# Mode mixing on 64x64 tiles, with the spectrum stored once and the head's loads and copies rearranged

## The chip, the cores and the metric

One core of one Trainium2 chip runs the whole program. The metric is device time in microseconds, from the first to the last instruction; smaller is better. TensorE is called PE in the rows, its weight loads PEld, VectorE DVE, ScalarE ACT, GpSimd POOL, SyncE SP. All arithmetic is in float32, and the trace shows each float32 matmul of the program as two pairs of a weight load and a matmul (two records of each kind).

## The reference

Thirty-two 64x64 images pass through four layers of a Fourier neural operator of width 32, then through an attention and a small transformer block. One layer, which is what the change touches, is:

```python
h_ft = jnp.fft.rfft2(h)
w_c = spec_wr[i] + 1j * spec_wi[i]
out_modes = jnp.einsum('bixy,ioxy->boxy', h_ft[:, :, :mx, :my], w_c)
spec = jnp.fft.irfft2(out_modes, s=(H, W))
conv = lax.conv_general_dilated(h, conv_w[i], (1, 1), 'SAME', dimension_numbers=dn)
conv = conv + conv_b[i][None, :, None, None]
h = leaky(spec + conv)
```

Only 16 x 16 modes are kept. The `einsum` is the mode mixing: for every one of the 256 modes a complex 32x32 matrix takes the 32 input channels to 32 output channels, for all 32 images.

## The kernel before

The images are handled as 16 pairs (`PAIRS`), and `T = 16*l + p` counts pair p of layer l. The DFTs are matmuls: `rows_forward` and `columns_forward` go to the spectrum, `mix(l)` multiplies it by the weights of layer l, `columns_back` and `spectral` go back and add into the same PSUM banks as the convolution. Each pair has its own forward and back steps, but `mix(l)` needs the spectrum of all 16 pairs and stands once per layer, at the layer's boundary.

`spec` holds the spectrum: partitions 0 to 63 carry real and imaginary parts of one half of the modes (`ql` = 0), partitions 64 to 127 the other half (`ql` = 1). There are 128 groups (`GROUPS`); a group n is a pair of modes, one in either partition half. In the free dimension `spec` has two slots of 32 images per group: the lower partitions fill slot 0 and the upper ones slot 1, and the other quarter-blocks are zeros, which POOL writes once at the start. So one matmul of all 128 rows, with the weights `wspec[:, n]` (128 rows x 64 columns) and 64 moving columns, mixes two modes at once without adding them together. `mix(l)` is four chunks `c` of 32 such matmuls, alternating between the two 64-column halves of the array (`half`). After each chunk DVE turns the result (`turn_modes`, L1355); chunk c may start when chunk c-2 has been turned, and `columns_back` waits for all four.

The real-part weights of the imaginary rows have to be negated: on ACT (`quarter(c, 1)`, L1216) and DVE (`quarter(c, 0)`, L1468) for layer 0, and piece by piece on DVE in the background of the layer before for the others (`negate`).

The head of the program gets the first layer's spectrum without going through the pairs: eight `SERIES` are transformed and `project` expands them, in 16 steps n of four matmuls of 256 columns each. Steps go round four PSUM banks; ACT copies the even steps into `spec` (L1211), DVE the odd ones (L1463), each step in two copies of 64 partitions. Then ACT and DVE wait for all 16 pieces of layer 0's weights (`s_first`), negate four quarters each, and PE waits chunk by chunk for both (L1216, L1468) before `mix(0)` (L630). SP issues the loads of the head in this order: series, DFT tables and constants, the second series, the two fixed parts of `xcol` (48 partitions each), `load_columns(0)` (48 partitions), the 16 weight pieces (L404), `load_columns(1)`. `convolve_first(0, 0)`, after `columns_back(0)`, is the first that reads `xcol`.

Of the kernel before, what the change touches and what calls it, by code (L numbers as in the profile page):

```python
# [13 lines left out]
B, H, W = 32, 64, 64  # L14
C = 32
# [27 lines left out]
def dft_constants():  # L43
# [20 lines left out]
    for qh in range(2):  # L64
        for kbh in range(2):
            for cg in range(2):
                for ql in range(2):
                    k1 = 4 * (2 * kbh + cg) + 2 * qh + ql
                    for il in range(2):
                        for at in range(2):  # L70
                            a = th * k1 * (4 * i16 + 2 * il + (at ^ (i16 >= 8)))
                            for fb in range(2):
                                iy[:, 0, fb, qh, kbh, cg, ql, il, 0, fb, :, at] = np.cos(a)
                                iy[:, 1, fb, qh, kbh, cg, ql, il, 0, fb, :, at] = -np.sin(a)
                                iy[:, 0, fb, qh, kbh, cg, ql, il, 1, fb, :, at] = np.sin(a)
                                iy[:, 1, fb, qh, kbh, cg, ql, il, 1, fb, :, at] = np.cos(a)
    for c in range(4):
# [13 lines left out]
def build(nc, ser_d, xcol_d, fixed_d, dft_d, fold_w_d, fold_p_d, proj_d, spec_d, conv_d, convb_d,  # L91
# [4 lines left out]
    with ExitStack() as ctx:  # L96
# [30 lines left out]
        ft = sb("ft", [128, 2 * MODES, C])  # L127
        spec = sb("spec", [128, GROUPS, 2, B])
        wspec = sb("wspec", [128, GROUPS, 2, C])
# [21 lines left out]
        s_bias = sem("s_bias")  # L151
        s_first = sem("s_first")
        s_zero = sem("s_zero")
        s_zspec = sem("s_zspec")
        s_fold = sem("s_fold")
# [16 lines left out]
        s_spec_dve = sem("s_spec_dve")  # L172
        s_w = sem("s_w")
        s_neg = sem("s_neg")
# [42 lines left out]
        resid = flat(xt, "p i c -> p (i c)")[:, 1024:1536].rearrange("p (b s) -> p b s", b=16)  # L217
        lq = flat(spec, "p g r b -> p (g r b)").rearrange("p (b h e s) -> p b h e s", b=B, h=2, e=NE)
        kr = flat(wspec, "p g r c -> p (g r c)").rearrange("p (b n t) -> p b n t", b=B, n=NH)
# [127 lines left out]
        def quarter(c, ql):  # L347

            return wspec[64 * ql + 32:64 * ql + 64].rearrange("p (k c n) a o -> p k c n a o", c=4, n=4)[:, :, c, :, 0, :]

        def spectrum_part(copy, X, q, ri, *how):

            p, qh, ql = X % PAIRS, q // 2, q % 2
            g = 64 * ql + 32 * ri
            return copy(spec[g:g + 32, 64 * qh:64 * qh + 64, ql, 2 * p:2 * p + 2].rearrange("p (y x) b -> p y b x", x=MODES),  # L355
                        columned(X + 2)[32 * q:32 * q + 32].rearrange("p (y r b x) -> p r y b x", y=4, r=2, b=2)[:, ri],
                        *how)
# [35 lines left out]
        def _(sp):  # L393
# [8 lines left out]
            def load_weights(l, q):  # L402
                n = GROUPS // PIECES
                sp.dma_start(wspec[:, n * q:n * q + n], spec_d[l, :, n * q:n * q + n]).then_inc(s_w if l > 0 else s_first, 16)  # L404

# [3 lines left out]
            def load_halo(T):  # L409
# [12 lines left out]
                for h in range(2):  # L422
                    to, of = TOP + n * h, n * h
                    for f in range(4):
                        g = 32 * (f ^ 2 * h)
                        sp.dma_start(halo[32 * f:32 * f + 32, k, 1, to:to + n],
                                     x_d[p, g:g + 32, of:of + n]).then_inc(s_side[k], 16)

            for k in range(2):
                sp.dma_start(xcol[XCOL:96, k], fixed_d).then_inc(s_xcol[k], 16)  # L430
            load_columns(0)
            for q in range(PIECES):
                load_weights(0, q)
            load_columns(1)
# [54 lines left out]
        def _(pool):  # L489
            nc.gpsimd.memset(spec[0:64, :, 1, :], 0.0).then_inc(s_zspec, 1)  # L490
            nc.gpsimd.memset(spec[64:128, :, 0, :], 0.0).then_inc(s_zspec, 1)
            pool.wait_ge(s_zspec, 2)
            nc.gpsimd.memset(halo[:, :, :, 0:TOP], 0.0).then_inc(s_zero, 1)
# [65 lines left out]
        def _(pe):  # L559
# [55 lines left out]
            def mix(l):  # L615
# [5 lines left out]
                for c in range(4):  # L621
                    pe.wait_ge(s_neg, c + 1 if l == 0 else 4 + NEGATED * l)
                    if l == 0:
                        pe.wait_ge(s_neg_act, c + 1)
                    reached(pe, s_zt, 4 * l + c - 1 if c >= 2 else 0)
                    for fb in range(2):
                        for k1 in range(8):
                            for half in range(2):
                                n = k1 * MODES + 4 * c + 2 * fb + half
                                z = mm(psum[64 * half:64 * half + 64, 6 - 2 * (c % 2) + fb, 64 * k1:64 * k1 + 64],  # L630
                                       wspec[:, n].rearrange("p a o -> p (a o)"),
                                       spec[:, n].rearrange("p a b -> p (a b)"), start=True, stop=True)
                    z.then_inc(s_mix, 1)
# [272 lines left out]
            for e in range(2):  # L906
                pe.wait_ge(s_free[e], SERIES)
            pe.wait_ge(s_zspec, 2)
            mix(0)
# [197 lines left out]
        def _(act):  # L1107
# [98 lines left out]
            for n in range(0, 2 * SERIES, 2):  # L1206
                b = n // 2
                act.wait_ge(s_mode, n + 1)
                for ql in range(2):
                    g = slice(64 * ql, 64 * ql + 64)  # L1210
                    z = copy(spec[g, 0:64, ql, b:B:SERIES].rearrange("p k a -> p a k"),  # L1211
                             psum[g, 4 + n % 4, 0:256].rearrange("p (a k) -> p a k", a=4), ACT.Identity)
                z.then_inc(s_free[0], 1)
            act.wait_ge(s_first, 16 * PIECES)
            for c in range(4):
                copy(quarter(c, 1), quarter(c, 1), ACT.Identity, scale=-1.0).then_inc(s_neg_act, 1)  # L1216
            act.wait_ge(s_bias, 16)
# [101 lines left out]
        def _(dve):  # L1319
# [23 lines left out]
            def negate(l, *pieces):  # L1343

                for piece in pieces:
                    c, ql = piece // 2, piece % 2
                    dve.wait_ge(s_w, 16 * PIECES * (l - 1) + 4 * PIECES * (c + 1))
                    half = wspec[64 * ql + 32:64 * ql + 64, 32 * c:32 * c + 32, 0, :]
# [109 lines left out]
            for n in range(1, 2 * SERIES, 2):  # L1458
                b = n // 2
                dve.wait_ge(s_mode, n + 1)  # L1460
                for ql in range(2):
                    g = slice(64 * ql, 64 * ql + 64)
                    z = vec.tensor_copy(spec[g, 64:128, ql, b:B:SERIES].rearrange("p k a -> p a k"),  # L1463
                                        psum[g, 4 + n % 4, 0:256].rearrange("p (a k) -> p a k", a=4))
                z.then_inc(s_free[1], 1)
            dve.wait_ge(s_first, 16 * PIECES)
            for c in range(4):
                vec.tensor_scalar(quarter(c, 0), quarter(c, 0), -1.0, None, ALU.mult).then_inc(s_neg, 1)  # L1468
            for l in range(NL):
# [246 lines left out]
def tower_inputs(t):  # L1716
# [77 lines left out]
    wi = np.asarray(t["L0_tok_spec_wi"]).swapaxes(3, 4).reshape(NL, C, C, MODES, 4, 2, 2).transpose(0, 6, 1, 5, 4, 3, 2)  # L1794
    spec = np.empty((NL, 2, 2, C, 2, 4, MODES, 2, C), np.float32)
    spec[:, :, 0, ..., 0, :], spec[:, :, 0, ..., 1, :] = wr, wi
# [40 lines left out]
```

## Time and profile before

| | |
|---|---|
| runs | 1099.62, 1101.33, 1104.21 us (median 1101.33) |
| profiled execution | its span is 1103.3 us; no other time of it is given, and nothing is known to lie around the span |
| PE | 1035.3 us busy, 94% |
| PE weight loads | 553.7 us, 50% |
| DVE | 597.0 us, 54% |
| ACT | 457.9 us, 42% |
| POOL | 162.8 us, 15% |

The shares are averages over the span. PE is busy nearly always outside the first 45 us and the last part, so what counts for the time is what PE does one after the other, and the few places where it waits.

### The profile page before, as it was taken

The numbers are of one execution on the slowest core, as the hardware profiler recorded it, in microseconds if no ns is written. First come the engines' busy times: TensorE is split into PE (matmuls) and PEld (weight loads), VectorE is DVE, ScalarE is ACT, GpSimd is POOL, SyncE is SP. The second block draws the span as 40 slices with busy tenths as digits, with TensorE's granted clock in tenths as the row PEclk, the third lists the DMA queues.
The fourth block names the chain that finished last, engine by engine and source line by source line (L and its number), as shares of the span: only waits on it lengthen the run. The fifth ranks groups of instructions, "written<-read, shape, count | busy, mean of one in ns | idle before, by whom it ended". The sixth has DMA issues, their size and how long they took to land.

```text
span 1103.3 us, 49166 instructions
## 1 busy us (share of the span) xinstructions
PE 1035.3 (94%) x22676; PEld 553.7 (50%) x22676; DVE 597.0 (54%) x632; ACT 457.9 (42%) x895; POOL 162.8 (15%) x312
## 2 busy tenths in 40 slices
PE   5899999899999999899999999899999999999985
PEld 2555555555455445555555554634443434466653
DVE  5577888655555556655556666311221333277754
ACT  3345655323334334223334443233444343556525
POOL 2022212011111111011111111111212112121100
PEclk9899999999999999999999999999999999999999
DMA  9288888479888888589889888477776555100000
GB/s 321 50 206 204 207 187 222 141 206 264 250 253 260 241 225 232 161 215 263 256 258 272 253 228 238 129 172 184 187 179 141 135 131 118 33 7 2 1 2 20
DMA packets 67005, 194.50 MB, mean 176 GB/s; under 512 B 22288, under 2 KB 24848, under 8 KB 59536
## 3 DMA queue, kind: packets, MB, share of 16 engines
q1 hardware_dynamic: 54512, 138.38, 46.6%
q0 software_dynamic: 12288, 52.97, 17.8%
q8 instruction: 179, 2.93, 1.2%
q14 instruction: 26, 0.21, 0.1%
HBM read 138.32 MB, written 52.95 MB: 173 GB/s over the span
## 4 chain that ended last, share of the span: by engine, by line
PE 85%; DVE 6%; issue 4%; ACT 2%; SPq 2%; DMA 1%; DVEq 0%; ACTq 0%
PE psum L687 16%; PE psum L673 15%; PE psum L719 12%; PE psum L701 7%; PE psum L658 5%; PE psum L645 5%; PE psum L591 4%; PE psum L578 4%; PE psum L630 2%; PE psum L735 2%; PE psum L743 1%; SPq L404 1%; DMA wspec<-in_spec 1%; DVE wspec L1430 1%; DVE vt L1362 1%
## 5 line engine op out<-in xcount | busy, mean ns | idle before, releaser
L1145 ACT ACTIVATE x_now<-psum,conv_bias 128x512 f32<-128x512 f32 x256 | 156.7, 687 | 377.9 <-PE psum L701 289.7
L1362 DVE STREAM_TRANSPOSE vt<-psum 128x1024 f32<-128x1024 f32 x64 | 126.0, 1969 | 172.1 <-PE psum L645 172.1
L1333 DVE STREAM_TRANSPOSE xt<-x_now 128x1024 f32<-128x1024 f32 x100 | 199.3, 2031 | 15.5 <-ACT x_now L1145 9.0
L1339 DVE STREAM_TRANSPOSE ft<-psum 128x1024 f32<-128x1024 f32 x50 | 100.8, 2017 | 190.7 <-PE psum L578 190.7
L687 PE MATMUL psum<-halo,conv 64*32 64x512 f32 x3072 | 188.9, 593 | 5.3 <-issue 5.2
L673 PE MATMUL psum<-halo,conv 128*128 128x512 f32 x384 | 182.3, 609 | 1.0 <-ACT x_now L1145 0.7
L515 POOL DMA_DIRECT2D activations<-x_now x192 | 94.4, 492 | 599.7 <-PE psum L687 408.4
L355 ACT ACTIVATE spec<-psum 32x128 f32<-32x128 f32 x372 | 143.5, 386 | 71.2 <-PE psum L591 67.3
L719 PEld LDWEIGHTS psum<-dft,vt 64*64 64x64 f32 x8192 | 130.0, 135 | 74.1 <-issue 72.8
L719 PE MATMUL psum<-dft,vt 64*64 64x64 f32 x8192 | 145.3, 221 | 0.8 <-issue 0.8
L673 PEld LDWEIGHTS psum<-halo,conv 128*128 128x128 f32 x384 | 67.3, 188 | 88.9 <-issue 80.1
L687 PEld LDWEIGHTS psum<-halo,conv 64*32 64x32 f32 x3072 | 54.3, 106 | 93.5 <-issue 89.5
L701 PE MATMUL psum<-halo,conv 64*32 64x512 f32 x1536 | 98.9, 592 | 0.8 <-issue 0.7
L645 PE MATMUL psum<-zt,dft 64*32 64x256 f32 x2048 | 74.7, 378 | 2.9 <-DVE vt L1362 1.5
L578 PE MATMUL psum<-xt,dft 64*32 64x512 f32 x800 | 63.4, 603 | 13.6 <-DVE xt L1333 10.9
L658 PE MATMUL psum<-xcol,conv 96*128 96x512 f32 x128 | 67.2, 630 | 0.4 <-ACT x_now L1145 0.4
L591 PEld LDWEIGHTS psum<-dft,ft 128*32 128x32 f32 x3200 | 48.2, 110 | 36.4 <-DVE ft L1339 22.7
L591 PE MATMUL psum<-dft,ft 128*32 128x64 f32 x3200 | 57.2, 222 | 7.3 <-DVE ft L1339 4.8
L645 PEld LDWEIGHTS psum<-zt,dft 64*32 64x32 f32 x2048 | 44.7, 106 | 35.1 <-issue 23.0
L522 POOL DMA_DIRECT2D tower_out<-ft x64 | 31.8, 504 | 201.9 <-ACT ft L1159 185.0
L701 PEld LDWEIGHTS psum<-halo,conv 64*32 64x32 f32 x1536 | 32.7, 106 | 44.7 <-issue 41.3
L1152 ACT ACTIVATE xt<-psum,q1b 128x512 f32<-128x512 f32 x64 | 38.6, 686 | 28.7 <-PE psum L735 28.7
(172 smaller groups left out, 796.5 us busy)
## 6 DMA issues: line engine op xcount, KB each, us to landing
halo<-activations SPq DMA_DIRECT2D x768, 132.0 KB, 3.4
activations<-x_now POOLq DMA_DIRECT2D x192, 264.0 KB, 4.1
wspec<-in_spec SPq DMA_DIRECT2D x64, 256.0 KB, 5.5
xcol<-in_xcol SPq DMA_DIRECT2D x16, 384.0 KB, 5.3
x_now<-in_ser SPq DMA_DIRECT2D x2, 1024.0 KB, 7.0
spec<-in_onehot SPq DMA_DIRECT2D x8, 256.0 KB, 5.4
wspec<-in_causal SPq DMA_DIRECT2D x8, 256.0 KB, 6.0
tower_out<-ft POOLq DMA_DIRECT2D x64, 8.0 KB, 3.5
```

What stands on the lines that cost most here:

```text
L355: return copy(spec[g:g + 32, 64 * qh:64 * qh + 64, ql, 2 * p:2 * p + 2].rearrange("p (y x) b -> p y b x", x=MODES), columned(X + 2)[32 * q ...
L578: z = mm(rowed[g:g + 32, f, :], ex[64 * f:64 * f + 64, :], xt[64 * f:64 * f + 64, at:at + 16, :], start=True, stop=True)
L591: z = mm(columned(n)[g:g + 32, 64 * kyb:64 * kyb + 64], ft[:, k0, :], ey[:, ri, :], start=(ri == 0), stop=(ri == 1))
L645: z = mm(backed[g:g + 32, cg, 256 * ri:256 * ri + 256], iy[64 * cg:64 * cg + 64, m, 32 * h:32 * h + 32], zt[64 * cg:64 * cg + 64, :, 2 * p ...
L658: mm(acc[u], conv0[:, u // 2, :], xcol[0:96, k, HALF * u:HALF * u + HALF], start=True, stop=False, skip_group_check=True)
L673: mm(acc[u], centre[l - 1][:, u // 2, :], window(T, 0, None, u, 0, 0), start=True, stop=False, skip_group_check=True)
L687: z = mm(acc[u][g:g + 32, :], weight[64 * f:64 * f + 64, s, :], window(T, 0, f, u, di, dj), start=False, stop=False, skip_group_check=True)
L701: z = mm(acc[u][g:g + 32, :], edge_x[l - 1][64 * f:64 * f + 64, h, r, :], window(T, 1, f, u, 0, -1 if s == 0 else 1), start=False, stop=p > 0,
L719: z = mm(acc[u][64 * s:64 * s + 64, at:at + 64], vt[64 * il:64 * il + 64, k, 4 * u + ih].rearrange("p r o -> p (r o)"), ix[64 * il:64 * il ...
L1145: copy(x_now[:, k, 16 * u:16 * u + 16, 0:G], acc[u].rearrange("p (i j) -> p i j", j=G), ACT.Prelu, bias=conv_bias[:, l:l + 1], alpha=SLOPE ...
L1333: vec.transpose(xt[:, 32 * m:32 * m + 32, :], src).then_inc(s_xt, 1)
L1362: vec.transpose(vt[:, k].rearrange("p h r o -> p (h r) o").rearrange("p y o -> p o y"), backed.rearrange("p a b -> p (a b)").rearrange("p ...
```

## The change

The zero blocks go. `spec` has one slot of 32 images per group, and the mixing of a group becomes two matmuls of 64 rows, 64 columns and 32 moving columns, one for each partition half. The result lands in another order, which the constants `iy` and the weights' layout on the host follow. POOL's two memsets of `spec` go with the zeros. The copies of the head take 128 partitions at once instead of twice 64. The weights are laid out so that quarter `c` is 32 adjoining groups; each quarter has a semaphore of its own, and the negation of a quarter waits for its four pieces only. SP issues the 16 weight pieces ahead of the two fixed parts of `xcol` and `load_columns(0)`.

```diff
-        spec = sb("spec", [128, GROUPS, 2, B])
+        spec_area = sb("spec", [128, 2 * GROUPS * B])
+        spec = spec_area[:, 0:GROUPS * B].rearrange("p (g b) -> p g b", b=B)
-        s_w = sem("s_w")
+        s_w = [sem("s_w0"), sem("s_w1"), sem("s_w2"), sem("s_w3")]
...
         def quarter(c, ql):
-            return wspec[64 * ql + 32:64 * ql + 64].rearrange("p (k c n) a o -> p k c n a o", c=4, n=4)[:, :, c, :, 0, :]
+            return wspec[64 * ql + 32:64 * ql + 64, 32 * c:32 * c + 32, 0, :]
...
-            return copy(spec[g:g + 32, 64 * qh:64 * qh + 64, ql, 2 * p:2 * p + 2].rearrange("p (y x) b -> p y b x", x=MODES),
+            return copy(spec[g:g + 32, 64 * qh:64 * qh + 64, 2 * p:2 * p + 2].rearrange("p (y x) b -> p y b x", x=MODES),
...
+            for q in range(PIECES):
+                load_weights(0, q)
             for k in range(2):
                 sp.dma_start(xcol[XCOL:96, k], fixed_d).then_inc(s_xcol[k], 16)
             load_columns(0)
-            for q in range(PIECES):
-                load_weights(0, q)
             load_columns(1)
...
-            nc.gpsimd.memset(spec[0:64, :, 1, :], 0.0).then_inc(s_zspec, 1)
-            nc.gpsimd.memset(spec[64:128, :, 0, :], 0.0).then_inc(s_zspec, 1)
-            pool.wait_ge(s_zspec, 2)
...
-                    pe.wait_ge(s_neg, c + 1 if l == 0 else 4 + NEGATED * l)
+                    pe.wait_ge(s_neg, c + 1 if l == 0 else 4 + NEGATED * (l - 1) + 2 * c + 2)
...
                             for half in range(2):
-                                n = k1 * MODES + 4 * c + 2 * fb + half
-                                z = mm(psum[64 * half:64 * half + 64, 6 - 2 * (c % 2) + fb, 64 * k1:64 * k1 + 64],
-                                       wspec[:, n].rearrange("p a o -> p (a o)"),
-                                       spec[:, n].rearrange("p a b -> p (a b)"), start=True, stop=True)
+                                k2, at = 2 * fb + half, 256 * fb + 32 * k1
+                                for ql in range(2):
+                                    g = slice(64 * ql, 64 * ql + 64)
+                                    z = mm(psum[64 * half:64 * half + 64, 6 - 2 * (c % 2) + ql, at:at + 32],
+                                           wspec[g, 32 * c + 4 * k1 + k2].rearrange("p a o -> p (a o)"),
+                                           spec[g, k1 * MODES + 4 * c + k2, :], start=True, stop=True)
...
                 act.wait_ge(s_mode, n + 1)
-                for ql in range(2):
-                    g = slice(64 * ql, 64 * ql + 64)
-                    z = copy(spec[g, 0:64, ql, b:B:SERIES].rearrange("p k a -> p a k"),
-                             psum[g, 4 + n % 4, 0:256].rearrange("p (a k) -> p a k", a=4), ACT.Identity)
-                z.then_inc(s_free[0], 1)
-            act.wait_ge(s_first, 16 * PIECES)
+                copy(spec[:, 0:64, b:B:SERIES].rearrange("p k a -> p a k"),
+                     psum[:, 4 + n % 4, 0:256].rearrange("p (a k) -> p a k", a=4), ACT.Identity).then_inc(s_free[0], 1)
             for c in range(4):
+                act.wait_ge(s_w[c], 4 * PIECES)
                 copy(quarter(c, 1), quarter(c, 1), ACT.Identity, scale=-1.0).then_inc(s_neg_act, 1)
...
                     c, ql = piece // 2, piece % 2
-                    dve.wait_ge(s_w, 16 * PIECES * (l - 1) + 4 * PIECES * (c + 1))
+                    dve.wait_ge(s_w[c], 4 * PIECES * (l + 1))
```

The DVE copies and negations of the head change as those of ACT do. The order of PE's work stays; only the mixing has other instructions. These are the rows of PE's program at the boundary into layer 1, before:

```order
L591 MATMUL psum<-dft,ft 32x64 x31
L630 MATMUL psum<-spec,wspec 64x64 [waits s_spec_dve,s_neg,s_spec,s_spec_act]
L630 MATMUL psum<-spec,wspec 64x64 x31
L630 MATMUL psum<-spec,wspec 64x64 [waits s_neg]
L630 MATMUL psum<-spec,wspec 64x64 x31
L630 MATMUL psum<-spec,wspec 64x64 [waits s_zt,s_neg]
```

And the same place after the change (line numbers are those of the changed file):

```order
L587 MATMUL psum<-dft,ft 32x64 x31
L628 MATMUL psum<-spec,wspec 64x32 [waits s_spec_dve,s_neg,s_spec,s_spec_act]
L628 MATMUL psum<-spec,wspec 64x32 x63
L628 MATMUL psum<-spec,wspec 64x32 [waits s_neg]
L628 MATMUL psum<-spec,wspec 64x32 x63
L628 MATMUL psum<-spec,wspec 64x32 [waits s_zt,s_neg]
```

A chunk has 64 matmuls of 32 columns where it had 32 of 64 columns; the waits stand where they stood. On SP, the loads of the head from the second series on, before:

```order
L395 DMA x_now<-in_ser 128x2048
L430 DMA xcol<-in_fixed 48x2048 x2
L407 DMA xcol<-in_xcol 48x2048
L404 DMA wspec<-in_spec 128x512 x16
L407 DMA xcol<-in_xcol 48x2048
```

And after:

```order
L394 DMA x_now<-in_ser 128x2048
L403 DMA wspec<-in_spec 128x512 x16
L431 DMA xcol<-in_fixed 48x2048 x2
L406 DMA xcol<-in_xcol 48x2048 x2
L434 DMA conv_bias<-in_convb 128x4
```

The three loads of 48 partitions have moved behind the sixteen weight pieces. On ACT, from the head's copies to the first eviction, after the change (before, eight pairs of copies `spec<-psum 64x4x64` stood in place of the first row, and one wait for `s_first` ahead of the four negations):

```order
L1206 ACTIVATE spec<-psum 128x4x64 [waits s_mode] x8
L1210 ACTIVATE wspec<-wspec 32x32x32 [waits s_w0]
L1210 ACTIVATE wspec<-wspec 32x32x32 [waits s_w1]
L1210 ACTIVATE wspec<-wspec 32x32x32 [waits s_w2]
L1210 ACTIVATE wspec<-wspec 32x32x32 [waits s_w3]
L1142 ACTIVATE x_now<-psum,conv_bias 128x16x32 [waits s_xt,s_acc,s_bias]
```

Eight copies have gone from ACT, and each negation has a wait of its own; DVE's program is changed in the same way.

## Rows read from the trace of the kernel before

**Rows 1.** The page: its first line, and the engines' busy time.

```profile
span 1103.3 us, 49166 instructions
...
PE 1035.3 (94%) x22676; PEld 553.7 (50%) x22676; DVE 597.0 (54%) x632; ACT 457.9 (42%) x895; POOL 162.8 (15%) x312
```

**Rows 2.** Timeline of PE's matmuls in the head: start, duration, engine, line, work.

```profile
19.92 4.37 PE L611 MATMUL psum<-series,proj 128*32 128x256 f32 x56 [0.55 <-ACT series L1114]
...
33.00 10.28 PE L630 MATMUL psum<-spec,wspec 128*64 128x64 f32 x256 [2.83 <-ACT wspec L1216]
44.62 1.10 PE L645 MATMUL psum<-zt,dft 64*32 64x256 f32 x32 [1.34 <-DVE zt L1355]
```

**Rows 3.** Timeline of all engines in the head: ACT, DVE and PE's weight loads.

```profile
21.07 10.16 ACT L1211 ACTIVATE spec<-psum 64x256 f32<-64x256 f32 x16 [1.20 <-PE psum L611]
...
21.20 0.20 PEld L611 LDWEIGHTS psum<-series,proj 128*32 128x32 f32 x4 [0.23 <-issue]
...
21.62 1.02 PEld L611 LDWEIGHTS psum<-series,proj 128*32 128x32 f32 x20 [0.23 <-issue]
...
21.92 10.02 DVE L1463 COPY spec<-psum 64x256 f32<-64x256 f32 x16 [4.16 <-PE psum L611]
...
31.80 3.88 ACT L1216 ACTIVATE wspec<-wspec 32x1024 f32<-32x1024 f32 x4 [0.58 <-DMA wspec<-in_spec]
31.96 2.49 DVE L1468 TENSOR_SCALAR wspec<-wspec 32x1024 f32<-32x1024 f32 x4
```

**Rows 4.** Busy time by stretch of the head; last columns clock, DMA share, GB/s.

```profile
core 0: us, PE busy (x) PEld busy (x) DVE busy (x) ACT busy (x) POOL busy (x), PEclk, DMA share, GB/s
9.00:11.00 2.00, 2.00 (x19) 0.64 (x4) 0.47 (x1) 0.00 (x0) 0.00 (x0) 1.00 1.05 401
11.00:16.00 5.00, 3.18 (x87) 1.90 (x85) 3.75 (x4) 0.94 (x5) 0.33 (x1) 1.00 1.01 205
...
18.00:27.00 9.00, 7.89 (x152) 3.52 (x145) 4.90 (x9) 6.21 (x12) 0.00 (x0) 0.81 1.05 387
```

**Rows 5.** Busy time by stretch: the mixing of layers 0, 1 and 2.

```profile
33.00:43.30 10.30, 10.28 (x256) 10.14 (x256) 5.20 (x6) 2.69 (x3) 0.00 (x0) 0.72 0.01 3
209.24:218.50 9.26, 9.26 (x264) 9.19 (x272) 3.75 (x3) 0.00 (x0) 0.00 (x0) 0.82 0.02 5
454.40:462.20 7.80, 7.75 (x264) 7.71 (x272) 3.78 (x4) 0.00 (x0) 0.00 (x0) 1.00 0.15 47
```

**Rows 6.** Timeline of PE at the boundaries into layers 1 and 2.

```profile
209.24 9.23 PE L630 MATMUL psum<-spec,wspec 128*64 128x64 f32 x256 [1.87 <-DVE spec L355]
...
454.45 7.69 PE L630 MATMUL psum<-spec,wspec 128*64 128x64 f32 x256 [1.87 <-DVE spec L355]
...
463.81 1.07 PE L645 MATMUL psum<-zt,dft 64*32 64x256 f32 x32
```

**Rows 7.** Timeline of PE: unbroken runs of small matmuls elsewhere in the program.

```profile
50.30 2.10 PE L719 MATMUL psum<-dft,vt 64*64 64x64 f32 x128
...
817.07 1.10 PE L776 MATMUL psum<-zn,fold_w 128*128 128x64 f32 x8
...
963.11 3.73 PE L565 MATMUL psum<-consts 128*128 128x128 f32 x32
```

**Rows 8.** One line's instructions: shortest, median and longest duration in ns.

```profile
L719 PE MATMUL psum<-dft,vt x8192: 213/218/268, 50.3 to 950.2; 64*64 64x64 f32 x200
...
L776 PE MATMUL psum<-zn,fold_w x32: 274/275/324, 817.1 to 1006.6; 128*128 128x64 f32 x32
```

**Rows 9.** The page: the instruction queue, and a DMA's issues with us to landing.

```profile
q8 instruction: 179, 2.93, 1.2%
...
halo<-activations SPq DMA_DIRECT2D x768, 132.0 KB, 3.4
```

**Rows 10.** One line's instructions: the copies into the spectrum, and an unstrided copy.

```profile
L355 DVE COPY spec<-psum x12: 366/372/378, 207.4 to 692.2; 32x128 f32<-32x128 f32 x12
...
L1114 ACT ACTIVATE series<-psum x4: 272/274/277, 13.7 to 19.6; 128x128 f32<-128x128 f32 x4
```

More of the change, by code:

```diff
@@ L72, in dft_constants @@
                             for fb in range(2):
[L73 to L76, printed above, removed]
+                                iy[:, 0, ql, fb, qh, kbh, cg, il, 0, fb, :, at] = np.cos(a)
+                                iy[:, 1, ql, fb, qh, kbh, cg, il, 0, fb, :, at] = -np.sin(a)
+                                iy[:, 0, ql, fb, qh, kbh, cg, il, 1, fb, :, at] = np.sin(a)
+                                iy[:, 1, ql, fb, qh, kbh, cg, il, 1, fb, :, at] = np.cos(a)
     for c in range(4):
@@ L151, in build @@
         s_bias = sem("s_bias")
-        s_first = sem("s_first")
         s_zero = sem("s_zero")
-        s_zspec = sem("s_zspec")
         s_fold = sem("s_fold")
@@ L217, in build @@
         resid = flat(xt, "p i c -> p (i c)")[:, 1024:1536].rearrange("p (b s) -> p b s", b=16)
-        lq = flat(spec, "p g r b -> p (g r b)").rearrange("p (b h e s) -> p b h e s", b=B, h=2, e=NE)
+        lq = spec_area[:].rearrange("p (b h e s) -> p b h e s", b=B, h=2, e=NE)
         kr = flat(wspec, "p g r c -> p (g r c)").rearrange("p (b n t) -> p b n t", b=B, n=NH)
@@ L403, in load_weights @@
                 n = GROUPS // PIECES
-                sp.dma_start(wspec[:, n * q:n * q + n], spec_d[l, :, n * q:n * q + n]).then_inc(s_w if l > 0 else s_first, 16)
+                sp.dma_start(wspec[:, n * q:n * q + n], spec_d[l, :, n * q:n * q + n]).then_inc(s_w[q // 4], 16)
             def load_columns(p):
@@ L907, in _ @@
                 pe.wait_ge(s_free[e], SERIES)
-            pe.wait_ge(s_zspec, 2)
             mix(0)
@@ L1460, in _ @@
                 dve.wait_ge(s_mode, n + 1)
[L1461 to L1466, printed above, removed]
+                vec.tensor_copy(spec[:, 64:128, b:B:SERIES].rearrange("p k a -> p a k"),
+                                psum[:, 4 + n % 4, 0:256].rearrange("p (a k) -> p a k", a=4)).then_inc(s_free[1], 1)
             for c in range(4):
+                dve.wait_ge(s_w[c], 4 * PIECES)
                 vec.tensor_scalar(quarter(c, 0), quarter(c, 0), -1.0, None, ALU.mult).then_inc(s_neg, 1)
@@ L1794, in tower_inputs @@
     wi = np.asarray(t["L0_tok_spec_wi"]).swapaxes(3, 4).reshape(NL, C, C, MODES, 4, 2, 2).transpose(0, 6, 1, 5, 4, 3, 2)
-    spec = np.empty((NL, 2, 2, C, 2, 4, MODES, 2, C), np.float32)
+    spec = np.empty((NL, 2, 2, C, 4, 2, 4, 4, 2, C), np.float32)
+    wr, wi = (a.reshape(NL, 2, C, 2, 4, 4, 4, C).transpose(0, 1, 2, 5, 3, 4, 6, 7) for a in (wr, wi))
     spec[:, :, 0, ..., 0, :], spec[:, :, 0, ..., 1, :] = wr, wi
```

## Prediction

> **What bounds the kernel now.** The page comes first: PE is busy 94% of 1103.3 us [rows 1], so the time moves only where PE's own work gets shorter or where PE stops waiting. The change touches PE in two places, the four mixings and the wait ahead of the first. The timeline of PE in the head shows that wait: the projection (L611) starts at 19.92, the mixing of layer 0 starts at 33.00 after 2.83 us in which PE does nothing, and the way back (L645) starts at 44.62 [rows 2]. ACT and DVE show what is late. Both copy spectrum without a pause, 16 copies in 10.16 us on ACT (until 31.23) and 16 in 10.02 us on DVE (until 31.94); ACT then waits 0.58 us for the last weights, and the first negation runs from 31.80 [rows 3]. Two things thus end within a microsecond of each other, the copies and the weight load, and the change shortens both. The granted clock matters too. In the 10.3 us of the first mixing it averages 0.72, in layer 1's 0.82, in layer 2's 1.00, for the same 256 pairs of records [rows 5], which take 10.28, 9.23 and 7.69 us [rows 2, 6]. Layer 3's looks like layer 2's.
>
> **The start of the first mixing.** A projection step is four matmuls, so eight pairs of records. At the lower clock four pairs take 0.42 us (21.20 to 21.62), and 20 at the full clock take 1.02 us, so a step takes 0.85 or about 0.42 us [rows 3]. A copy takes 10.16 / 16 = 0.635 us. With two copies a step, an engine needs 1.27 us for its step while PE makes two steps in 0.85: PE waited for copies. With one copy it needs 0.635, and PE sets the pace. I take the price of a 128-partition copy to be that of the 64-partition one, since the form has the same 256 elements per partition. From 21.62, with two of 16 steps done, 14 x 0.43 = 6.0 us lead to 27.6; 0.3 us until the copy starts (the first step's 0.85 us end at 20.77, its copy starts at 21.07) and 0.6 for the copy make 28.5 on DVE, 28.1 on ACT. Before it was 31.94.
>
> The weights must not be later. The 11.00 to 16.00 stretch, in which the fixed parts and the first columns (48 partitions) travel, moves 205 GB/s, while the weights alone move at 387 GB/s [rows 4]. After the change the 16 pieces (4.19 MB) follow the second series, which is through at about 11 to 12 us: 10.8 us more, so all have landed by 23, the first quarter by 15. They stop mattering. What is moved back, 1.18 MB, takes 5 to 6 us at 205 to 245 GB/s, lands by 29, with the second columns by 32, and is first wanted by `convolve_first` one microsecond after L645, at 39 or later: 7 us of cover. Without that cover each late microsecond would cost one.
>
> One negation takes ACT 3.88 / 4 = 0.97 us and DVE 2.49 / 4 = 0.62 us [rows 3]. Both are done with the first quarter at 29.1, PE starts at about 29.25: **3.75 us earlier**. The other quarters follow at 0.97 us while a chunk takes 1.9, so they hide. POOL's memsets were over long before and return nothing.
>
> **The mixing itself.** A mixing now has 256 matmuls of 64 rows, 64 columns and 32 moving columns: 512 record pairs in place of 256. On four tiles of that size the nearest row is L719, also 64x64 on alternating row and column halves, but with 64 moving columns: 128 pairs in 2.10 us, (2.10 - 0.22) / 127 = 14.8 ns a pair [rows 7, 8]. The old mixing took 7.69 / 256 = 30 ns [rows 6]. Had it the same pace, the new one would take 512 x 14.8 = 7.6, with its tail 7.8 us, against 7.69. Do 32 columns go faster than 64? L776 and L565 bear on it: 128-column weights with 64 moving columns go at (1.10 - 0.275) / 7 = 118 ns, with 128 moving columns at (3.73 - 0.275) / 31 = 111 ns [rows 7, 8]. Halving the moving side below the width of the weights bought nothing; the pace is that of filling 128 weight columns. The same ratio, 64 weight columns to 32 moving ones, is what the mixing now has. Scaled from those two rows, a tile needs 56 to 59 ns a pair, four tiles 13.9 to 14.8 ns. The bounds are 13.9 and, from 2.10 / 128, 16.4 ns: 7.1 to 8.6 us a mixing. I take 14.8: **+0.1 us for each of four**, between -0.6 and +0.9.
>
> **The clock in the first mixing.** [...] After, PE is unbroken in the projection from 19.92 and pauses from 27.85 to 29.25, 1.4 us. [...]
>
> **The rest.** The copies of later layers (372 ns on DVE for 128 elements) write with half the stride. An unstrided ACT copy of 128 elements takes 274 ns [rows 10]; if the stride were all of the difference, four in a row ahead of three mixings would save up to 1.2 us, and the same loss is the other bound. Nothing shows which, I take none. The later waits for `s_neg` and `s_w` come sooner or the same, on pieces finished microseconds earlier. From L645 on PE is the bound, and nothing else in layer 0 is waited for that was not already there, so the head's gain reaches the end.
>
> Sum: -3.75 - 2.5 + 3 x 0.1 = -5.95 us. The profiled execution would go from 1103.3 to 1097.4. That execution stands 2.0 us above the median of 1101.33; layer 1's slower clock (9.23 - 7.69 = 1.5 us) is of that size. Against the median the sum gives **1095.4 us**.
>
> **The rivals.**
> *A, the forecast:* 1093.5 to 1097.5, chance 0.55.
> *B, the clock stays low in the first mixing.* One of three boundary pauses was followed by it. Then only the start is gained, less the dearer mixing: 3.4 us, 1097.9. Chance 0.17.
> *C, 32 columns take half the time of 64.* Four tiles would then need 7.4 ns a pair and 3.9 us a mixing, 4 x 3.9 = 15.6 us less than in A: 1080. Against it is L776. Chance 0.10. [...]
> *D, PE cannot be fed (the other side).* 45,352 weight loads and matmuls need 179 instruction fetches [rows 1, 9], 253 each. A mixing has 512 such instructions now and 1024 after, so a fetch every 1.9 us in place of 3.9. The densest stretch seen over 512 instructions is the old mixing; L719 shows the wanted pace for 256 only. If each fetch cost the 3.4 us that a small DMA takes to land [rows 9], a mixing would take 13.6 us: -3.75 + 3.3 + 3 x 5.9 = +17.3, 1118.6. It decides the sign from (5.95 / 4 + 7.8) / 4 = 2.3 us a fetch on. For it: nothing in the trace has run so long at this pace. Against: fetches run ahead, and a packet occupies its engine only 1.2% x 16 x 1103 / 179 = 1.2 us. Chance 0.09. [...]
> *E, the start does not move as far*, because projection or copies are dearer than taken: a lower clock over the whole projection makes it 16 x 0.85 = 13.6 us, longer than the copies were. Gain 0 to 2 us: 1099.5 to 1101.3. Chance 0.09.
>
> **How the numbers follow.** A measurement of this kernel tells a change from none at about 0.5%, 5.5 us, so the edge is 1095.8, and A lies on both sides of it, a little more below. Faster by more than that: 0.6 of A and C, 0.43. Within: the rest of A, B, E and a little of D, 0.49. Slower: D, 0.08. The range 1090 to 1101.5 holds A, B and E; C and D, 0.19, are left out.
>
> **What would show it.** Step by step: L611's successor copies ending near 28.4; the first mixing starting at 29.2 to 29.5; its 512 pairs at 14 to 16 ns where the clock is 1.0, and 7.6 to 7.9 us in layers 2 and 3; the clock at 1.0 through the first mixing; the way back starting at 38 to 39 with no wait for `xcol`. Wrong would be a mixing of 4 us (C) or over 9 us at full clock (D), a first mixing at 0.5 clock (B), or its start after 31 us (E).

## The result and the profile after

The changed kernel takes 1129.89 us (median of four runs, 1129.07 to 1136.68) against 1100.93 for the kernel before on the same chips: a ratio of 1.025, 95% interval 1.0216 to 1.0284. It is slower by 29 us where 6 us less were forecast. The profiled execution has a span of 1128.2 us, 24.9 more than the one of before. A span is 1.8 us shorter than the time of its run (1128.2 and 1129.97), so the profiled execution of the kernel before took about 1105.1 us, 4.2 above its median (the prediction had 2.0); that makes 24.9 out of 29. The page of the changed kernel, the lines that answer to [rows 1, 9]:

```profile
span 1128.2 us, 51195 instructions
...
PE 1055.5 (94%) x23700; PEld 568.0 (50%) x23700; DVE 592.3 (53%) x624; ACT 454.2 (40%) x887; POOL 155.8 (14%) x310
...
q8 instruction: 187, 3.06, 1.2%
```

PE has 1024 more records of either kind, and eight more instruction fetches. The timeline of PE in the head, to be held against [rows 2]:

```profile
19.28 8.70 PE L607 MATMUL psum<-series,proj 128*32 128x256 f32 x128 [0.56 <-ACT series L1111]
29.63 1.00 PE L628 MATMUL psum<-spec,wspec 64*64 64x32 f32 x53 [1.64 <-DVE wspec L1459]
31.86 2.90 PE L628 MATMUL psum<-spec,wspec 64*64 64x32 f32 x127 [1.23 <-issue]
35.20 7.34 PE L628 MATMUL psum<-spec,wspec 64*64 64x32 f32 x255 [0.44 <-issue]
42.89 2.35 PE L628 MATMUL psum<-spec,wspec 64*64 64x32 f32 x77 [0.35 <-issue]
46.59 1.96 PE L643 MATMUL psum<-zt,dft 64*32 64x256 f32 x32 [1.35 <-DVE zt L1349]
```

The head did what it should: the projection runs unbroken, the mixing starts at 29.63 in place of 33.00. But it now takes until 45.24, and PE stops in it after 53, 180, 435 pairs of weight load and matmul, and each stop is marked "issue": PE waits for nothing that the profile names. The timelines of the later mixings, against [rows 6]:

```profile
213.35 13.89 PE L628 MATMUL psum<-spec,wspec 64*64 64x32 f32 x512 [1.87 <-DVE spec L354]
227.18 3.66 PE L685 MATMUL psum<-halo,conv 64*32 64x512 f32 x32
...
462.65 6.65 PE L628 MATMUL psum<-spec,wspec 64*64 64x32 f32 x312 [1.87 <-ACT spec L354]
470.86 2.07 PE L628 MATMUL psum<-spec,wspec 64*64 64x32 f32 x128 [1.57 <-issue]
474.77 2.15 PE L628 MATMUL psum<-spec,wspec 64*64 64x32 f32 x72 [1.84 <-issue]
476.85 3.44 PE L685 MATMUL psum<-halo,conv 64*32 64x512 f32 x32
...
708.95 8.85 PE L628 MATMUL psum<-spec,wspec 64*64 64x32 f32 x390 [1.87 <-DVE spec L354]
719.04 2.05 PE L628 MATMUL psum<-spec,wspec 64*64 64x32 f32 x122 [1.25 <-issue]
```

Two things are to be seen. Between stops 128 pairs take 2.07 us, (2.07 - 0.22) / 127 = 14.6 ns each, the pace forecast, and then PE stands for 1.6 to 1.8 us, and again 128 pairs later. And layer 1's mixing does not stop at all and is still 13.89 us long: its clock is low throughout, 0.51 in the mean, and 256 instructions take 13.89 / 4 = 3.5 us. The busy time by stretch, against [rows 5]; the third number from a row's end is the granted clock:

```profile
core 0: us, PE busy (x) PEld busy (x) DVE busy (x) ACT busy (x) POOL busy (x), PEclk, DMA share, GB/s
29.60:45.20 15.60, 13.49 (x512) 12.90 (x512) 5.32 (x6) 2.55 (x3) 0.00 (x0) 0.60 0.06 11
45.20:52.00 6.80, 5.45 (x41) 2.44 (x40) 3.18 (x2) 0.00 (x0) 0.00 (x0) 0.66 0.24 80
213.40:227.20 13.80, 13.80 (x516) 13.68 (x516) 3.75 (x3) 0.00 (x0) 0.00 (x0) 0.51 0.02 4
227.20:231.00 3.80, 3.80 (x51) 1.18 (x56) 1.25 (x1) 0.00 (x0) 0.00 (x0) 0.53 0.49 141
462.60:476.90 14.30, 10.71 (x520) 10.34 (x524) 3.75 (x3) 0.00 (x0) 0.00 (x0) 0.75 0.05 15
476.90:480.20 3.30, 3.30 (x43) 0.92 (x48) 1.25 (x1) 0.00 (x0) 0.00 (x0) 0.54 0.51 164
708.90:721.10 12.20, 10.91 (x515) 10.79 (x518) 3.75 (x3) 0.00 (x0) 0.00 (x0) 0.73 0.03 10
```

The four mixings take 15.6, 13.9, 14.3 and 12.1 us, together 55.9 against 34.9: 21.0 us more. The start gave back 3.4. The low clock goes on behind three of them, in stretches of 6.8, 3.8 and 3.3 us at 0.66, 0.53 and 0.54, in work that the change did not touch. The 32 pairs of L685 take 3.66 and 3.44 us there; this is their row behind layer 2's mixing in the kernel before, where they stand on L687:

```profile
462.06 1.95 PE L687 MATMUL psum<-halo,conv 64*32 64x512 f32 x32
```

From the end of a mixing to the next matmuls of the same kind (L717 in layer 0, L699 in layers 1 and 2; L719 and L701 before) it is 8.6, 4.3 and 4.1 us, against 7.0, 2.5 and 2.5 before: 4.8 us lost. 21.0 - 3.4 + 4.8 = 22.4 of the 24.9 us; the rest was not followed.

Two theories came out of this. **S, the supply:** PE's instructions come in packets of 256, one every 3.5 to 3.9 us, and a mixing that wants 1024 of them in 7.6 us has to wait for three. **A, the clock:** the mixing in its new form runs at the lower clock, and leaves the low clock to the work behind. A rival to both, **W**, is that such pairs are slow by themselves. How often packets come is seen in the DMA view, the instruction queue in the stretch of layer 2's mixing, here of the changed kernel (14.3 us long):

```profile
q8 instruction: 4, 0.07, 1.6%
```

and here of the kernel before (7.8 us long):

```profile
q8 instruction: 2, 0.03, 1.4%
```

That is a packet each 3.6 us after and each 3.9 us before: the new mixing has twice the instructions and gets its packets hardly faster than the old one drew them.

### The profile page after: what moved, and what is told of

It reads as the page before. It is cut to its first block, busy times and chain, and to the rows that moved or that the text cites. A ratio compares the mean times of both kernels' runs of the same rounds, so it can differ in the third digit from the quotient of the medians.

```text
span 1128.2 us, 51195 instructions
## 1 busy us (share of the span) xinstructions
PE 1055.5 (94%) x23700; PEld 568.0 (50%) x23700; DVE 592.3 (53%) x624; ACT 454.2 (40%) x887; POOL 155.8 (14%) x310
## 4 chain that ended last, share of the span: by engine, by line
PE 84%; DVE 6%; issue 5%; ACT 2%; DMA 2%; SPq 1%; DVEq 0%; ACTq 0%
PE psum L685 16%; PE psum L671 15%; PE psum L717 12%; PE psum L699 7%; PE psum L656 5%; PE psum L643 5%; PE psum L587 4%; PE psum L574 4%; PE psum L628 3%; PE psum L733 2%; DMA conv_bias<-in_convb 2%; PE psum L741 1%; DVE wspec L1424 1%; DVE vt L1356 1%; SPq L403 1%
## 5 line engine op out<-in xcount | busy, mean ns | idle before, releaser
L685 PE MATMUL psum<-halo,conv 64*32 64x512 f32 x3072 | 195.2, 605 | 7.2 <-issue 7.2
L717 PEld LDWEIGHTS psum<-dft,vt 64*64 64x64 f32 x8192 | 130.2, 135 | 75.3 <-issue 74.0
L717 PE MATMUL psum<-dft,vt 64*64 64x64 f32 x8192 | 145.6, 221 | 1.7 <-issue 1.6
L685 PEld LDWEIGHTS psum<-halo,conv 64*32 64x32 f32 x3072 | 54.9, 107 | 98.6 <-issue 94.5
L699 PE MATMUL psum<-halo,conv 64*32 64x512 f32 x1536 | 98.8, 592 | 0.8 <-issue 0.7
L574 PE MATMUL psum<-xt,dft 64*32 64x512 f32 x800 | 62.8, 602 | 12.2 <-DVE xt L1327 10.7
L628 PE MATMUL psum<-spec,wspec 64*64 64x32 f32 x2048 | 49.0, 266 | 14.1 <-issue 6.7
L628 PEld LDWEIGHTS psum<-spec,wspec 64*64 64x64 f32 x2048 | 47.6, 192 | 16.0 <-issue 16.0
```

The lines of the kernel that those rows point to most:

```text
L628: z = mm(psum[64 * half:64 * half + 64, 6 - 2 * (c % 2) + ql, at:at + 32], wspec[g, 32 * c + 4 * k1 + k2].rearrange("p a o -> p (a o)"), s ...
L685: z = mm(acc[u][g:g + 32, :], weight[64 * f:64 * f + 64, s, :], window(T, 0, f, u, di, dj), start=False, stop=False, skip_group_check=True)
L699: z = mm(acc[u][g:g + 32, :], edge_x[l - 1][64 * f:64 * f + 64, h, r, :], window(T, 1, f, u, 0, -1 if s == 0 else 1), start=False, stop=p > 0,
L717: z = mm(acc[u][64 * s:64 * s + 64, at:at + 64], vt[64 * il:64 * il + 64, k, 4 * u + ih].rearrange("p r o -> p (r o)"), ix[64 * il:64 * il ...
```

## Experiments

**n64: more moving columns, the same instructions.**

```diff
-  z = mm(psum[..., at:at + 32], wspec[g, ...], spec[g, k1 * MODES + 4 * c + k2, :], ...)
+  n, wide2 = k1 * MODES + 4 * c + k2, 32 if fb == 1 and k1 == 7 else 64
+  z = mm(psum[..., at:at + wide2], wspec[g, ...], spec_area[g, 32 * n:32 * n + wide2], ...)
```

> The changed kernel, but every mixing matmul moves 64 columns in place of 32 (its group and the next; the 32 columns too many are overwritten by the next matmul of the same tile, the last one of a bank moves 32). The same 1024 weight loads and matmuls a mixing, twice the moving columns. Theory S (supply: PE gets its instructions in packets of 256, one about every 3.9 us, and stops at the packets' ends): nothing changes, about 1127 to 1132 us, mixings of 12 to 15 us, gaps of 1 to 2 us every 128 pairs where the clock is full. Theory A (activity: 32 moving columns keep the array so idle that the granted clock stays low, and the low clock is the loss): the clock returns to 1.00 in the mixings, 7.6 to 8 us each, about 1098 us. Theory W (a pair of 64 columns of weights is slow on four tiles with so few moving columns): also faster than 32 columns, 1098 to 1105 us.

Measured: 1118.08 us, ratio 1.0174 (1.0137 to 1.0212) to the kernel before; neither theory's number. The timeline of its PE in layer 1, and then its busy time by stretch in three mixings:

```profile
208.54 1.81 PE L629 MATMUL psum<-spec,wspec 64*64 64x64 f32 x107 [1.87 <-DVE spec L354]
210.53 2.09 PE L629 MATMUL psum<-spec,wspec 64*64 64x64 f32 x128 [0.18 <-issue]
213.98 2.09 PE L629 MATMUL psum<-spec,wspec 64*64 64x64 f32 x127 [1.36 <-issue]
217.53 2.10 PE L629 MATMUL psum<-spec,wspec 64*64 64x64 f32 x128 [1.46 <-issue]
221.08 0.55 PE L629 MATMUL psum<-spec,wspec 64*64 64x64 f32 x22 [1.46 <-issue]
```

```profile
29.60:43.40 13.80, 8.62 (x512) 8.03 (x512) 5.32 (x6) 2.54 (x3) 0.00 (x0) 1.00 0.06 12
208.50:221.60 13.10, 8.61 (x519) 8.04 (x522) 3.75 (x3) 0.00 (x0) 0.00 (x0) 1.00 0.01 4
...
453.40:466.20 12.80, 9.69 (x520) 9.29 (x524) 3.75 (x3) 0.00 (x0) 0.00 (x0) 0.88 0.05 16
```

Twice the moving columns make the kernel faster than 32 columns do, by 10.2 us between the two profiled spans. The clock is back at 1.00 or 0.88, as A says, and the stops remain, as S says: at the full clock 128 pairs, 256 instructions, start every 3.45 to 3.55 us here (3.3 to 3.9 us in the other mixings) and run for 2.1 of them. W falls: 64x64 pairs go at 14.6 to 14.8 ns with 32 or 64 moving columns.

A chunk has 128 pairs too, but chunks end at 128, 256 and 384 pairs, and the stops come at 107, 235, 362 and 490, inside chunks, where PE's program has no wait. What ends the stops is in the trace's DMA records. The instruction packets of this stretch are under way from 208.17 to 209.12, 211.57 to 212.57, 215.11 to 216.06 and 218.72 to 219.65 us. PE goes on about 1.4 us after the end of each (210.53, 213.98, 217.53 and 221.08), and the next packet sets out 1.0 to 1.2 us after that: 1.1 + 1.0 + 1.4 make the 3.5 us. All twelve stops of `n64` and all six of the changed kernel end 1.2 to 1.6 us behind a packet. This shows S directly.

The mixings are still 12.2 to 13.8 us long, 51.9 in all, 17.0 more than before. Its profiled span is 1118.0, 14.7 us over the one of before: 17.0 less the head's 3.4 leaves 13.6 of them. So S costs about 17 us. A costs about 4 in the mixings (55.9 - 51.9) and 4.8 behind them, where `n64` loses nothing (7.0, 2.5 and 2.5 us, as before): most of the 10.2 us. The trace shows the size of a packet twice: the stops are 127 to 128 pairs, so 254 to 256 instructions, apart, and the 47,400 weight loads and matmuls of the changed kernel came with 187 packets, 253 each.

**split32: 1024 instructions in twice the time.** The kernel before, each matmul cut in two:

```diff
+  for s in range(2):
+      at = 64 * k1 + 32 * s
-      z = mm(psum[..., 64 * k1:64 * k1 + 64], wspec[:, n], spec[:, n], ...)
+      z = mm(psum[..., at:at + 32], wspec[:, n], spec[:, n, s, :], ...)
```

> The kernel before, with each mixing matmul (128 rows, 64 weight columns, 64 moving columns) cut into two of 32 moving columns with the same weights. 1024 instructions a mixing, but only two tiles. Filling 64 weight columns on two tiles sets the pace at 29 ns a pair as before, so 15 us a mixing and 68 instructions a microsecond, the old rate. Theory S: no gaps, the clock as before, 4 x 7.5 us more and a little for the first mixing: 1131 to 1135 us. Theory A: the clock falls in all four mixings and 512 pairs take 59 ns, 25 to 30 us each: above 1160 us. If the pace went by moving columns after all, mixings of 7.7 us plus stops: 1101 to 1115 us.

Measured: 1135.47 us, 1.0326 (1.0301 to 1.035), at the upper end of what S expected. The timeline of PE in layer 2:

```profile
464.14 16.68 PE L632 MATMUL psum<-spec,wspec 128*64 128x32 f32 x512 [1.87 <-DVE spec L355]
```

512 pairs without a stop: at 16.68 / 4 = 4.2 us for 256 instructions PE never outruns the packets. That 32 moving columns cost no less than 64 is seen again: at the full clock (469.4 to 480.6 us) 391 pairs take 11.20 us, 28.6 ns each, and the old mixing's took (7.69 - 0.22) / 255 = 29.3 ns [rows 6]. The clock of that mixing and of the stretch behind it, by busy time:

```profile
464.10:480.90 16.80, 16.76 (x520) 16.75 (x528) 3.79 (x4) 0.00 (x0) 0.00 (x0) 0.90 0.05 14
480.90:485.00 4.10, 4.10 (x96) 1.63 (x85) 2.53 (x2) 0.00 (x0) 0.97 (x2) 1.00 0.70 194
```

At 0.90 and 1.00 it is not the 0.51 and 0.75 of the changed kernel: of the float32 mixings with 32 moving columns only those on four 64-row tiles went that low, and why is open.

**halfmix: fewer instructions.** The kernel leaves half of the modes unmixed.

```diff
+  if fb == 1 and k1 > 0:
+      continue
+  size = 256 if fb == 1 else 32
-  z = mm(psum[..., at:at + 32], wspec[g, ...], spec[g, ...], ...)
+  z = mm(psum[..., at:at + size], wspec[g, ...], spec_area[g, 32 * n:32 * n + size], ...)
```

> The changed kernel with half of the modes left unmixed: of each chunk the 32 matmuls of the second half of its modes are replaced by four of 256 moving columns, which keep the output filled. 72 pairs a chunk, so 576 instructions a mixing in place of 1024, and the 32-column matmuls in the same form and order. At 14.7 ns for a 32-column pair and about 0.45 us for four wide ones a mixing needs 5.6 us if it is never stopped. Theory S: 576 instructions are 2.25 packets at about 3.8 us, so one or two stops in each mixing and a length of 7 to 9.5 us, against 12 to 15.6 of the whole one; 1098 to 1108 us. Theory A alone: no stops but 26.6 ns a pair where the clock is low, 8 to 9 us in all four mixings and the low clock for 3 us behind them, 1108 to 1115 us.

Measured: 1103.4 us, 0.9997 (0.9969 to 1.0026). The mixings take 9.9, 6.3, 8.3 and 8.6 us against 15.6, 13.9, 14.3 and 12.1. PE stops once in layer 0 (2.0 us) and in layer 2 (0.5 us), and nowhere for more than 0.1 us in layers 1 and 3, where S expected one or two stops in each. The clock is 0.83, 1.00, 0.80 and 0.63. It lies between the theories and tells only that the loss shrinks with the number of instructions.

**spread: the chunks set among the convolution.**

```diff
-  mix(l)
-  convolve_rows(T, 1)
-  columns_back(T)
-  convolve_columns(T, 0)
-  convolve_columns(T, 1)
+  mix(l, (0, 1)); convolve_rows(T, 1); mix(l, (2,)); convolve_columns(T, 0)
+  mix(l, (3,)); convolve_columns(T, 1); columns_back(T)
```

> The changed kernel with the chunks of mixings 1 to 3 set among the convolution: chunks 0 and 1, convolve_rows(T, 1), chunk 2, convolve_columns(T, 0), chunk 3, convolve_columns(T, 1), then columns_back. Theory S: about 4 us of matmuls with 512 columns, which need few instructions, lie between the chunks and let one packet arrive, so 2 to 4 us less at each of three boundaries, 1117 to 1124 us, and shorter gaps. Theory A: the wide matmuls bring the clock back as well, and the chunks run at 1.9 us each: 1108 to 1118 us, with no gaps at packets' ends.

Measured: 1136.68 us, 1.0349 (1.0305 to 1.0393), slower than the change itself; both expectations missed. The timeline of PE behind layer 1's mixing shows one reason:

```profile
228.92 1.25 PE L628 MATMUL psum<-spec,wspec 64*64 64x32 f32 x71 [1.73 <-issue]
230.09 1.09 PE L699 MATMUL psum<-halo,conv 64*32 64x512 f32 x16
231.53 1.10 PE L643 MATMUL psum<-zt,dft 64*32 64x256 f32 x32 [0.34 <-DVE zt L1351]
234.77 1.93 PE L643 MATMUL psum<-zt,dft 64*32 64x256 f32 x32 [2.14 <-DVE vt L1358]
```

The stops stayed (1.73 us), and the columns of the convolution, moved ahead, no longer cover DVE's turning of `columns_back`: PE waits 2.14 us for `vt` here and 2.19 us in each of the next two layers, where these waits were 0.5 us. The clock did come back among the wide matmuls, to 1.00, 0.86 and 1.00 in layers 1 to 3.

**head and old_loads: the head's part done alone, and undone.** `head` is the kernel before with quarters, four semaphores and the new load order; `old_loads` is the changed kernel with the old load order, and all four quarters waited for before the first negation:

```diff
+  for k in range(2):
+      sp.dma_start(xcol[XCOL:96, k], fixed_d).then_inc(s_xcol[k], 16)
+  load_columns(0)
   for q in range(PIECES):
       load_weights(0, q)
-  for k in range(2):
-      sp.dma_start(xcol[XCOL:96, k], fixed_d).then_inc(s_xcol[k], 16)
-  load_columns(0)
   load_columns(1)
```

> The kernel before with the head's part of the change alone: weights laid out by quarters and loaded ahead of the fixed rows, four semaphores, each quarter negated on its own; mixing, zero blocks and 64-partition copies as before. The copies end at 31.9 us as before and set the start of the first mixing: 32.6 to 32.8 in place of 33.0, so 1100 to 1101 us, not to be told from before. If the last weights were the bound and not the copies, the start would move by more than 2 us and the time with it.

> The changed kernel with the head's loads in the old order and both engines waiting for all four quarters before the first negation, as before the change; mixing, single storage and 128-partition copies as changed. This is the head's load order undone. The copies end at about 28.6 us but the last weights land at 31.8 again, so the first mixing starts at about 33 us, 3.4 us later than in the changed kernel: 1131 to 1134 us. If the weights' order gained nothing the time would be that of the changed kernel, 1130.

Measured: `head` 1101.05 us, 0.9984 (0.9959 to 1.0009), no difference; its copies still set the start. `old_loads` 1134.45 us, 1.0281 (1.0225 to 1.0336), not to be told from the change by its time; its timeline on ACT shows the step:

```profile
27.65 0.60 ACT L1206 ACTIVATE spec<-psum 128x256 f32<-128x256 f32 x1 [0.24 <-PE psum L607]
31.32 3.89 ACT L1211 ACTIVATE wspec<-wspec 32x1024 f32<-32x1024 f32 x4 [3.07 <-DMA wspec<-in_spec]
```

ACT waits 3.07 us for weights, and the mixing starts at 32.51 in place of 29.63. Copies and load order have to change together to gain their 3 us.

**twos and twos_fill: a faster kernel with the old mixing?** Both start from `head`; the projection's steps fill whole banks and are copied 512 elements at a time. `twos_fill` also puts four matmuls on constants ahead of each mixing:

```diff
-  z = copy(spec[g, 0:64, ql, b:B:SERIES]..., psum[g, 4 + n % 4, 0:256]..., ACT.Identity)
+  z = copy(spec[g, 0:64, ql, :].rearrange("p k (a s) -> p s a k", s=SERIES)[:, n:n + 2], psum[g, 4 + n % 4, :]..., ACT.Identity)
...
+  for _ in range(4):
+      mm(spare[:, 0:256], fold_w[:, 0, :], fold_w[:, 0:2, :].rearrange("p a n -> p (a n)"), start=True, stop=True)
   mix(l)
```

> The kernel before, old mixing and zero blocks, with the head's loads as changed and the projection's steps taken in twos: eight steps that fill a whole PSUM bank, copied by 64-partition copies of 512 elements in place of 256, half as many. If a copy's price is 0.3 us and 1.2 ns an element, 16 copies of 0.9 us make about 7.4 us on each engine in place of 10.1, the first mixing starts near 30.5 us, and the time is 1097 to 1100 us. If a copy costs by the element alone nothing changes, 1101 us.

> As twos, with four matmuls of 256 columns on constants ahead of each mixing, whose result nothing reads, in PE's pause there (1.7 us of PE work at the full clock; the pause before was 2.8 us in the head and 1.9 us at the boundaries). If the pause is what lets the granted clock fall in the first mixing, it now stays at 1.00 and the first mixing takes 7.7 us: 2 to 3 us less than twos, 1094 to 1098 us. If the clock falls for another reason, as twos.

Measured: 1105.09 us, 1.0011 (0.9989 to 1.0033), and 1101.12 us, 0.9981 (0.9957 to 1.0004): neither beats the kernel before. A copy of 512 elements takes 1.08 us, not 0.9, so the first mixing of `twos` starts at 32.40. With the filling matmuls the clock still was low in part of the first mixing:

```profile
33.40:42.70 9.30, 9.23 (x256) 9.12 (x256) 5.27 (x6) 1.75 (x2) 0.00 (x0) 0.82 0.02 4
```

But they ended early, and PE still paused for 2.12 us, so that this does not tell whether the pause lets the clock fall. The timeline of PE:

```profile
29.35 1.99 PE L910 MATMUL psum<-fold_w 128*128 128x256 f32 x8
33.46 9.23 PE L631 MATMUL psum<-spec,wspec 128*64 128x64 f32 x256 [2.12 <-ACT wspec L1220]
```

**one_pass and one_pass_128: both mixings with half the instructions.** Reading the upper halves of the float32 numbers makes each matmul one pair (256 records of either kind in a mixing of `one_pass`, 128 in one of `one_pass_128`):

```diff
+  w16 = wspec[...].bitcast(mybir.dt.bfloat16)
+  m16 = spec[...].bitcast(mybir.dt.bfloat16)
-  z = mm(psum[...], wspec[...], spec[...], start=True, stop=True)
+  z = mm(psum[...], w16[:, 1::2], m16[:, 1::2], start=True, stop=True)
```

> The changed kernel with the mixing's two operands read as the upper 16 bits of each float32 number (bfloat16, less exact), so that each matmul is one pair of weight load and matmul in place of two. Same 256 matmuls a mixing on the same tiles in the same order, 512 instructions in place of 1024. [...]
Measured: 1097.92 us, 0.9967 (0.9929 to 1.0004), and 1092.2 us, 0.9897 (0.9865 to 0.9929). Only the second is clear of the kernel before. The mixings take 7.2, 4.9, 5.3 and 5.3 us on 64x64 tiles, 5.2, 4.3, 4.3 and 4.3 with 128 rows and the zeros. Of the stops a part is now PE waiting for DVE's turning of two chunks before (0.92 us in layer 3 of the second), which I had not counted, so neither time is the expected one. The 7 ns a pair of the first expectation was an estimate: in layer 1 of `one_pass` 128 pairs take 1.24 us at a clock of 1.00, 9.7 ns each. The order is that of S: the form with half the instructions is the faster one, although the head gives the other 3 us, and PE never stops for "issue" in its mixings, where it does in all four of the other (0.3 to 1.6 us). But the order does not single S out: the clock is lower on the 64x64 tiles as well, 0.50 against 0.72 and 0.75 in the mixings of layers 2 and 3, and 0.50 against 0.85 and 0.80 in the 3 to 4 us behind them. `one_pass_128` is the only kernel here that beats both, at less exact arithmetic in the mixing; in float32 none did.

## Why the prediction was wrong, step by step

*The start of the first mixing* was right: DVE's copies end at 28.65 (forecast 28.5), the start is 29.63 (forecast 29.25), so 3.4 us were gained of 3.75; the weights were there in time, ACT and DVE negating from 28.26 and 28.69 without a wait for them, and nothing waited for `xcol`.

*The mixing itself* is the step that failed. Its pace was right, 14.6 ns a pair in the runs between stops, and that a smaller moving side buys nothing was right too (n64, split32). Wrong was to carry L719's pace, shown over 128 pairs, to 512 pairs: -2.5 us in the first mixing and +0.1 in each of the others measure +5.3, +4.7, +6.6 and +4.5. This was rival D, held for 0.09: it named a packet every 1.9 us as the demand and 13.6 us a mixing at 3.4 us a packet; measured are 3.3 to 3.9 us a packet where PE runs dry, and mixings of 12.1 to 15.6. D's 3.4 us was the landing of another transfer, of 132 KB, and no run shows that the two waits are the same; that it comes so close may be luck. "Fetches run ahead", which spoke against D, had no row beside it. The trace of the kernel before shows it (packets were under way from 456.37 to 457.24 and from 460.36 to 461.24 us, while PE ran unbroken from 454.45 to 462.14), but not how far ahead: in `n64` the next packet sets out only 1.0 to 1.7 us after PE has gone on with the one before. The row to go by was the old mixing, which the prediction itself calls the densest stretch of 512 instructions: two packets in 7.8 us. It shows the rate that was drawn and not the most that could be had, but nothing showed more.

*The clock in the first mixing* was wrong as well: 0.60 in place of 1.00, and low clocks in the others that the sum did not have. No run shows the -2.5 us of the sum, 7.8 in place of 10.28 at the full clock: this first mixing took 15.6 us at 0.60, that of `n64` 13.8 us at 1.00. The forecast went by PE's shorter pause ahead of the mixing, 1.4 us after 2.83. `n64`, with the same tiles and as many instructions but 64 moving columns, had the same pause (1.63 us, 1.64 in the changed kernel) and ran at 1.00, 1.00, 0.88 and 0.87: the pause did not decide it, the form of the mixing did. Rival B had the low clock for the first mixing alone, none for the others and for what stands behind them, and that is why the time went past D's 1118.6, which `n64`, with its higher clock, meets at 1118.08.

*The rest*, that the stride costs or gains nothing, was right: DVE's copies ahead of the mixing take 1.55 us for four, as before.

## What to carry to other kernels

Before cutting matmuls into more and smaller ones, count PE's instructions: a float32 matmul is four in these traces (two weight loads, two matmuls), and in this kernel PE gets about 70 a microsecond, a packet of 256 each 3.3 to 3.9 us, when it has run dry. Compare that with the densest long stretch of the trace, not with a short burst. And look behind the changed stretch as well: here work that was not touched paid 4.8 us for a clock of 0.53 to 0.66.

## What the runs showed of the hardware

Stops of PE for want of instructions come as "issue", 127 or 128 pairs of weight load and matmul or a multiple of that apart, and end 1.2 to 1.6 us after an instruction packet has come (`n64` in layer 1: 210.53, 213.98, 217.53, 221.08). On four 64x64 tiles at full clock a pair takes 14.6 to 14.8 ns for 32 as for 64 moving columns, on two 128x64 tiles 28.6 and 29.3 ns. Layer 1's unbroken 13.89 us of 64x64 matmuls with 32 moving columns ran at 0.51; `n64`, with 64 moving columns, at 1.00 there. Why the clock was higher in layers 2 and 3, 0.75 and 0.73, is not settled. Of the 3.5 us between packets the transfer takes about 1 us (1.6% x 16 x 14.3 / 4 = 0.9); what fills the 1.1 us before it and the 1.4 us behind it, no run shows.
